# Vision tower: seven of eight first-level index columns picked on TensorE instead of three

## The edit

Seven index columns of level 1 are picked by one-hot products on TensorE, one stays a gather. The index rows are no longer loaded by a transfer that repeats them on all partitions: the index columns are cast to f32 by VectorE and spread over the partitions by transposes on TensorE. The tokenizer weights are loaded ahead of x1. TensorE does the fused weight products before the one-hot products. GpSimd makes its constants before it waits for the indices. VectorE's memsets of qk come after the one-hot comparisons. The order of waits and the banks of PS follow from this.

```diff
@@ -42,6 +42,7 @@
 T1, T2 = 64, 16
 P0, P1, P2 = 3, 12, 48
 HOT = 3
+NH = 7
 X1 = (64 // 2) ** 2 // 128
 ZR = T1 + T2
 NB = H // 4
@@ -171,8 +172,7 @@
 
         x1_sb = hid[:, :, :].rearrange("p f n -> p (f n)").rearrange("p (k n) -> p k n", k=X1)
         hot = [room[:, X1 * 128 * i:X1 * 128 * (i + 1)].rearrange("p (k n) -> p k n", k=X1) for i in range(2)]
-        row_i = flat3[:, 2400:2400 + HOT * 128].bitcast(I32)
-        row_f = flat3[:, 2400 + HOT * 128:2400 + 2 * HOT * 128]
+        idx1_f = flat3[:, 2400:2408]
         n_e, n_p = NEXP * NF * NCLS * B, 2 * NF * 3 * B
         hexp = flat3[:, 0:n_e].rearrange("p (c f t) -> p c f t", c=NEXP, f=NF)
         hcls = flat3[0:NCLS * B, n_e + n_p:n_e + n_p + C]
@@ -202,13 +202,13 @@
         s_vc = sem("s_vc")
         s_wsum = sem("s_wsum")
         s_bw = sem("s_bw")
-        s_row, s_hot = sem("s_row"), sem("s_hot")
+        s_row, s_hot, s_bc = sem("s_row"), sem("s_hot"), sem("s_bc")
         s_fps = sem("s_fps")
         s_fsb, s_zc = sem("s_fsb"), sem("s_zc")
         s_zall = sem("s_zall")
         s_wt = sem("s_wt")
         s_const = sem("s_const")
-        W_STEPS, T_STEPS, Z_STEPS = HOT + 12, HOT + 20, HOT + 30
+        W_STEPS, T_STEPS, Z_STEPS = NH + 12, NH + 20, NH + 30
         s_carrier = sem("s_carrier")
 
         scores, maxed = sems("scores", U), sems("maxed", U)
@@ -306,18 +306,17 @@
             sp.dma_start(idx2_sb[:, :], idx2).then_inc(s_idx, 16)
             sp.dma_start(idx1_sb[:, :], idx1).then_inc(s_idx, 16)
             sp.dma_start(idx0_sb[:, :], idx0).then_inc(s_idx, 16)
-            sp.dma_start(row_i, idx1_row.broadcast_to([128, HOT * 128])).then_inc(s_row, 16)
-            sp.dma_start(x1_sb, x1.rearrange("(k p) n -> p k n", p=128)).then_inc(s_row, 16)
             for dst, src in ((w0_sb, w0), (w1_sb, w1), (w2_sb, w2), (wf_sb, wf),
                              (b012_sb[:, :], b012), (bf_sb[:, :], bf)):
                 sp.dma_start(dst, src).then_inc(s_tw, 16)
+            sp.dma_start(x1_sb, x1.rearrange("(k p) n -> p k n", p=128)).then_inc(s_row, 16)
             sp.dma_start(w_raw[:, :, 0:3 * C], wqkv).then_inc(s_aw, 16)
             sp.dma_start(w_raw[:, :, 3 * C:4 * C], wproj).then_inc(s_aw, 16)
             sp.dma_start(gq_sb[:, :], gqkv.broadcast_to([128, C])).then_inc(s_aw, 16)
             sp.dma_start(gp_sb[:, :], gproj.broadcast_to([128, C])).then_inc(s_aw, 16)
             sp.dma_start(mb2_sb[:, :], mb2.broadcast_to([128, C])).then_inc(s_aw, 16)
 
-            sp.wait_ge(s_fsb, HOT + 1)
+            sp.wait_ge(s_fsb, 1)
             for b in range(B):
                 sp.dma_start(zall[ZR:128, b, :], fused[0:48, 0, :]).then_inc(s_zall, 16)
             sp.dma_start(mw1_sb[:, :, :], mw1).then_inc(s_fw, 16)
@@ -416,13 +415,6 @@
         def _(pool):
             pool.iota(patch_no[:, :], pattern=[[128, X1]], base=0, channel_multiplier=1,
                       allow_small_or_imprecise_dtypes=True).then_inc(s_pool, 1)
-            pool.wait_ge(s_idx, 48)
-            for t in range(2):
-                pool.indirect_dma_start(gath2[:, t, :], None, x2, bass.IndirectOffsetOnAxis(idx2_sb[:, t:t + 1], 0))\
-                    .then_inc(s_g12, 16)
-            for t in range(8 - HOT):
-                pool.indirect_dma_start(gath1[:, t, :], None, x1, bass.IndirectOffsetOnAxis(idx1_sb[:, t:t + 1], 0))\
-                    .then_inc(s_g12, 16)
             pool.memset(ident[:, :], 0.0).then_inc(s_zero, 1)
             pool.memset(identb[:, :], 0.0).then_inc(s_zero, 1)
             pool.wait_ge(s_zero, 2)
@@ -436,6 +428,13 @@
                       allow_small_or_imprecise_dtypes=True).then_inc(s_pool, 1)
             pool.iota(pos[:, :, :], pattern=[[0, 2], [128, NC]], base=0, channel_multiplier=1,
                       allow_small_or_imprecise_dtypes=True).then_inc(s_pool, 1)
+            pool.wait_ge(s_idx, 48)
+            for t in range(2):
+                pool.indirect_dma_start(gath2[:, t, :], None, x2, bass.IndirectOffsetOnAxis(idx2_sb[:, t:t + 1], 0))\
+                    .then_inc(s_g12, 16)
+            for t in range(8 - NH):
+                pool.indirect_dma_start(gath1[:, t, :], None, x1, bass.IndirectOffsetOnAxis(idx1_sb[:, t:t + 1], 0))\
+                    .then_inc(s_g12, 16)
             for j in range(NC * GP):
                 pool.indirect_dma_start(gath0[:, j // GP, j % GP, :], None, x0,
                                         bass.IndirectOffsetOnAxis(idx0_sb[:, j:j + 1], 0)).then_inc(s_g0, 16)
@@ -634,13 +633,13 @@
                     out_t(1, 1)
 
 
-            for i in range(HOT):
-                act.wait_ge(s_fps, i + 1)
-                nc.scalar.copy(gath1[:, 8 - HOT + i, :], PS[:, i, 0:B * P1]).then_inc(s_fsb, 1)
             for k in range(11):
-                act.wait_ge(s_fps, HOT + k + 1)
+                act.wait_ge(s_fps, k + 1)
                 nrow = GP * P0 if k == 0 else 96
-                nc.scalar.copy(fused[0:nrow, k, :], PS[0:nrow, k % 8, 0:C]).then_inc(s_fsb, 1)
+                nc.scalar.copy(fused[0:nrow, k, :], PS[0:nrow, 2 + k % 6, 0:C]).then_inc(s_fsb, 1)
+            for i in range(NH):
+                act.wait_ge(s_fps, 12 + i + 1)
+                nc.scalar.copy(gath1[:, 8 - NH + i, :], PS[:, 2 + i % 5, 0:B * P1]).then_inc(s_fsb, 1)
             for k in range(8):
                 act.wait_ge(s_fps, W_STEPS + k + 1)
                 dst = (x2T if k < 4 else x1T)[:, :, 4 * (k % 4):4 * (k % 4) + 4, :]
@@ -676,18 +675,21 @@
             V = nc.vector
 
             V.memset(ones[:, :], 1.0).then_inc(s_bw, 1)
+            dve.wait_ge(s_idx, 48)
+            V.tensor_copy(idx1_f, idx1_sb[:, :]).then_inc(s_hot, 1)
+            dve.wait_ge(s_tw, 96)
+            V.tensor_copy(b012_wide[:, :, :], b012_sb[:, :].unsqueeze(2).broadcast_to([64, 3, 128])).then_inc(s_bw, 1)
+            dve.wait_ge(s_pool, 1)
+
+            dve.wait_ge(s_bc, 1)
+            for i in range(NH):
+                if i >= 2:
+                    dve.wait_ge(s_fps, 12 + i - 1)
+                V.tensor_tensor(hot[i % 2][:, :, :],
+                                PS[:, i // 4, 128 * (i % 4):128 * (i % 4 + 1)].unsqueeze(1).broadcast_to([128, X1, 128]),
+                                patch_no[:, :].unsqueeze(2).broadcast_to([128, X1, 128]), ALU.is_equal).then_inc(s_hot, 1)
             for q in qk:
                 V.memset(q[96:98, 1, :, :], 1.0)
-
-            dve.wait_ge(s_row, 32)
-            V.tensor_copy(row_f, row_i).then_inc(s_hot, 1)
-            dve.wait_ge(s_hot, 1)
-            dve.wait_ge(s_pool, 1)
-            for i in range(HOT):
-                if i >= 2:
-                    dve.wait_ge(s_fps, i - 1)
-                V.tensor_tensor(hot[i % 2][:, :, :], row_f[:, 128 * i:128 * (i + 1)].unsqueeze(1).broadcast_to([128, X1, 128]),
-                                patch_no[:, :].unsqueeze(2).broadcast_to([128, X1, 128]), ALU.is_equal).then_inc(s_hot, 1)
             V.memset(neg_half[:, :], -0.5)
             for vals in vals2:
                 last = V.memset(vals[:, :, :, D:32], 0.0)
@@ -696,14 +698,11 @@
             for vals in vals2:
                 last = V.memset(vals[:, :, :, D:D + 1], 1.0)
             last.then_inc(s_bw, 1)
-            dve.wait_ge(s_tw, 96)
-            dve.wait_ge(s_bw, 2)
-            V.tensor_copy(b012_wide[:, :, :], b012_sb[:, :].unsqueeze(2).broadcast_to([64, 3, 128])).then_inc(s_bw, 1)
-
-            dve.wait_ge(s_g12, 16 * (10 - HOT))
-            dve.wait_ge(s_fsb, HOT)
+
+            dve.wait_ge(s_g12, 16 * (10 - NH))
             V.tensor_copy(pat2.rearrange("p b (t n) -> p b t n", t=2), gath2.rearrange("p t (b n) -> p b t n", b=B))\
              .then_inc(s_pat, 1)
+            dve.wait_ge(s_fsb, 11 + NH)
             V.tensor_copy(pat1.rearrange("p b (t n) -> p b t n", t=8), gath1.rearrange("p t (b n) -> p b t n", b=B))\
              .then_inc(s_pat, 1)
 
@@ -712,8 +711,8 @@
                 last = V.tensor_reduce(wabs[:, k:k + 1], w_raw[:, :, a:b], AX.XY, ALU.add, apply_absolute_value=True)
             last.then_inc(s_wsum, 1)
 
-            dve.wait_ge(s_fps, W_STEPS)
-            V.tensor_copy(zbias[:, :], PS[:, 3, 0:C]).then_inc(s_vc, 1)
+            dve.wait_ge(s_fps, 12)
+            V.tensor_copy(zbias[:, :], PS[:, 7, 0:C]).then_inc(s_vc, 1)
 
             V.memset(hid[:, :, 0:NCLS], 0.0)
             dve.wait_ge(s_wsum, 2)
@@ -1014,37 +1013,40 @@
                 return T.matmul(o_, l, r, start=first, stop=final)
 
 
-            for i in range(HOT):
-                pe.wait_ge(s_hot, i + 2)
-                if i == 0:
-                    pe.wait_ge(s_row, 32)
-                for k in range(X1):
-                    last = mm(PS[:, i, 0:B * P1], hot[i % 2][:, k, :], x1_sb[:, k, :], k == 0, k == X1 - 1)
-                last.then_inc(s_fps, 1)
+            pe.wait_ge(s_id, 2)
+            pe.wait_ge(s_hot, 1)
+            for i in range(NH):
+                last = T.transpose(PS[:, i // 4, 128 * (i % 4):128 * (i % 4 + 1)],
```

(40 more changed lines are left out.)

## What the kernel has to compute

```python
def _level(x, idx, W, b, p, gp):
    t = x.reshape(Bsz, C, h, p, h, p).transpose(0, 2, 4, 3, 5, 1).reshape(Bsz, h * h, p * p * C)
    t = t[:, idx]
    t = t.reshape(Bsz, h * h // gp, gp * p * p * C)
    return t @ W.T + b
...
outs = [outs[0]] + [_interp_linear(o, n_tokens) for o in outs[1:]]
y = jnp.concatenate(outs, axis=-1)
return y @ Wf.T + bf
...
h = _L0_tok_ref(x, W0, b0, W1, b1, W2, b2, Wf, bf, idx0, idx1, idx2)
h = h + _L0_attn_ref(_layernorm(h, axis=-1), w_qkv, g_qkv, w_proj, g_proj)
h = h + _L0_ffn_ref(_layernorm(h, axis=-1), moe0_W1, ...)
```

## Where the time went without the edit

| what | value |
|---|---|
| median of 3 runs | 508.31 us (507.71 to 520.07) |
| profiled execution, time | 508.39 us |
| profiled execution, span | 506.5 us |
| TensorE busy | 426.8 us (84%) |
| VectorE busy | 340.0 us (67%) |
| GpSimd busy | 197.4 us (39%) |
| time from one gather to the next, late in the start-up (L440) | 1.25 us |
| 32 gathers of the finest level: first start, last start | 14.76 us, 55.87 us |
| GpSimd constants between the gathers (L426 to L437) | 13.08 to 14.58 us |
| first gather starts, on arrival of the indices (L421) | 3.90 us |
| first column picked on TensorE: start, its copy by ScalarE | 11.07 us, 15.68 us |
| other memsets of VectorE (L691 to L697) | 16.85 to 17.93 us |
| two pattern copies of VectorE (L705, L707) | 0.96 and 0.95 us |
| last transfer of the weights of the tokenizer issued | 6.93 us |
| TensorE busy, 40 to 50 us and 50 to 60 us | 0.93 and 0.82 us |
| granted clock, 0 to 40, 40 to 50, 50 to 90 us | 1.00, 0.76, 0.50 |

### Its profile

One profiled execution on the slowest core, in us unless ns is written; L12 is line 12 of the kernel. 1 busy time (PEld: TensorE's weight loads), 2 busy tenths in 40 slices (PEclk: granted clock), 3 DMA queues, 4 the chain that ended last, 5 costly groups with the idle time before them and its releaser, 6 DMA issues.

```text
span 506.5 us, 10315 instructions
## 1 busy us (share of the span) xinstructions
PE 426.8 (84%) x3352; PEld 327.7 (65%) x3352; DVE 340.0 (67%) x956; ACT 277.5 (55%) x495; POOL 197.4 (39%) x252
## 2 busy tenths in 40 slices
PE   1992144695999999999999999999999998988897
PEld 1992122453586778677776868686878667675765
DVE  6461054658687878787878887787978757574432
ACT  1330022172767666776767677767666675756231
POOL 5877314334435252526253434435252515021400
PEclk9997555676899999999999999999999999999999
DMA  7554005415232334435262625252543534200001
GB/s 183 124 135 110 12 1 140 112 56 119 55 86 60 103 103 103 125 78 140 65 164 56 167 86 117 93 125 90 113 113 89 126 83 113 56 2 17 12 4 28
DMA packets 28003, 45.14 MB, mean 89 GB/s; under 512 B 6754, under 2 KB 21912, under 8 KB 27976
## 3 DMA queue, kind: packets, MB, share of 16 engines
q1 hardware_dynamic: 25496, 41.94, 32.8%
q0 software_dynamic: 1424, 2.07, 2.0%
q10 hardware_dynamic: 1056, 0.79, 0.7%
HBM read 30.34 MB, written 12.58 MB: 85 GB/s over the span
## 4 chain that ended last, share of the span: by engine, by line
PE 62%; DVE 14%; POOL 9%; issue 8%; DMA 4%; ACT 1%; SPq 1%; POOLq 0%; DVEq 0%; ACTq 0%
PE PS L1014 57%; POOL gath L440 6%; DVE negmax L830 6%; PE PS L1177 2%; DVE o L874 2%; DMA qk<-shiftT 2%; POOL aw_sb L424 1%; PE PS L1197 1%; PE PS L1287 1%; DVE recip L872 1%; DMA parts<-room 1%; PE PS L1326 1%; DMA qk<-parts 1%; DVE shift L842 1%; POOL i_p L522 1%
## 5 line engine op out<-in xcount | busy, mean ns | idle before, releaser
L830 DVE TENSOR_REDUCE negmax<-PS 128x4 f32<-128x1024 f32 x96 | 116.7, 1219 | 50.5 <-PE PS L1014 50.5
L1014 PE MATMUL PS<-qk 96*128 96x256 bf16 (+1 forms) x768 | 120.9, 283 | 9.2 <-DMA qk<-parts 4.6
L564 ACT ACTIVATE probs<-PS 128x1024 f32<-128x1024 f32 x96 | 96.1, 1020 | 44.0 <-PE PS L1014 43.5
L1014 PE MATMUL PS<-xnT,mw_sb 96*128 96x250 f32 x384 | 94.8, 378 | 11.6 <-DVE o L874 10.9
L1014 PEld LDWEIGHTS PS<-qk 96*128 96x128 bf16 (+1 forms) x768 | 71.9, 100 | 35.9 <-issue 12.2
L1014 PEld LDWEIGHTS PS<-xnT,mw_sb 96*128 96x128 f32 x384 | 67.0, 190 | 20.3 <-issue 13.8
L548 ACT ACTIVATE hid<-PS,mb_sb 128x250 f32<-128x250 f32 x96 | 44.8, 466 | 56.2 <-PE PS L1014 56.2
L1014 PE MATMUL PS<-mw_sb,hid 128*128 128x192 f32 x384 | 73.7, 330 | 0.0
L1014 PEld LDWEIGHTS PS<-mw_sb,hid 128*128 128x128 f32 x384 | 62.1, 190 | 6.7 <-issue 5.8
L1014 PE MATMUL PS<-probs,vals 128*32 128x256 f32 x768 | 52.9, 394 | 0.8 <-ACT probs L564 0.7
L528 POOL TENSOR_TENSOR sc_n<-sc_n,neg_half 128x2 f32<-128x2 f32 x16 | 11.1, 694 | 72.9 <-DVE sc_n L956 72.9
(11 more groups left out here) (175 smaller groups left out, 656.6 us busy)
## 6 DMA issues: line engine op xcount, KB each, us to landing
qk<-parts SPq DMA_DIRECT2D x192, 96.0 KB, 3.0
parts<-room SPq DMA_DIRECT2D x48, 192.0 KB, 3.3
aw_sb<-in_aw SPq DMA_DIRECT2D x20, 288.0 KB
out<-o_sb SPq DMA_DIRECT2D x16, 96.0 KB, 3.5
out<-o_sb SPq DMA_DIRECT2D x16, 91.5 KB
mw_sb<-in_mw SPq DMA_DIRECT2D x2, 576.0 KB
hid<-in_x SPq DMA_DIRECT2D x1, 768.0 KB, 6.7
zall<-aw_sb ACTq DMA_DIRECT2D x2, 384.0 KB
```

Source lines behind the costliest of these rows:

```text
L564: nc.scalar.activation(probs[:, u % 4, :, :, :].rearrange("p a c n -> p (a c n)"), PS[:, 2 * (u % 2):2 * (u % 2) + 2, :].rearrange("p a n ...
L830: V.tensor_reduce(negmax[:, 2 * u:2 * u + 2, :], PS[:, 2 * (u % 2):2 * (u % 2) + 2, :].rearrange("p a (c n) -> p a c n", c=NC), AX.X, ALU. ...
L1014: return T.matmul(o_, l, r, start=first, stop=final)
```

## On the chip

The kernel now needs 2.2% more time.

| | before | after |
|---|---|---|
| executions of the comparison, us | 507.71, 508.31, 520.07, 520.56 | 516.67, 517.40, 521.50, 520.85 |
| profiled execution: time, span | 508.39 us, 506.5 us | 516.67 us, 514.9 us |

The kernel became slower: ratio 1.0218, 95% interval 1.0118 to 1.0318; whether by more than 2% stays open. The two profiled executions, in which TensorE had its full clock at the end of the loop (granted clock 1.00 from 470 to 505 us), differ by 8.4 us of span.

What follows compares the result with a forecast made beforehand. It took the start-up chain on TensorE and VectorE to replace GpSimd's gathers as the bound: picking ends near 33 us, transposes start near 41, zall lands near 60.5, loop starts about 2 us later, giving 510 us, range 503.5 to 514.5.

Steps and rivals of the forecast that it cites:

- TensorE's time for the products ahead of the picks and for the first pick: Start-up on TensorE: slow start of 2 us plus 5.5 us of products, then picked columns at 2.60 us each.
- The gathers set the start of the loop before: Start-up before the change: the loop waits for first-level gathers, with 12 us of slack on TensorE and VectorE.
- GpSimd would be done 6.9 us earlier: GpSimd's start-up: four gathers at 1.25 us each and about 1.9 us of constants go; alone this would give 501.4 us.
- The weights are there at 7.6 us: Start-up transfers: the weights for TensorE's fused products, now done first, are there at 7.6 us.
- A slow start of 2 us, and 5.5 us of products, so picking starts near 15 us: TensorE after the weights arrive: these two terms put the start of picking near 15 us and its end near 33.
- The last one-hot is built near 29.5 us: VectorE in the start-up: it builds the last one-hot only when the fifth column is done, near 29.5 us.
- VectorE's queue then takes 11.5 us to the transposes: Behind the last one-hot: memsets, pattern copies and weight sum delay TensorE's transposes to near 41 us, not 26.85.
- 19.7 us from the transposes to the landing of zall: Start-up from TensorE's transposes on: 19.7 us as before, so zall lands near 60.5 us.
- a dip of a microsecond or two: TensorE's wait in the start-up: a clock dip there could add a microsecond or two.
- The rest follows one to one: From loop start to kernel time: the loop starts about 2 us later, and the kernel is predicted at 510 us.
- The range: Whole kernel: 503.5 to 514.5 us around 510; within 2% 90%, slower by over 2% 7%, faster by over 2% 3%.

## Afterwards

### Why the prediction was wrong

The prediction was 510 us in a range of 503.5 to 514.5; the comparison gave 519.12 us, and the profiled execution 516.67. It had the direction and the mechanism; the start of the loop, which it put about 2 us later, came 11.15 us later. What failed is a term of its sum, TensorE's time for the products ahead of the picks and for the first pick: put at 10.1 us (7.5 and 2.6), it took 15.3 (10.3 and 5.0), as TensorE ran at half pace through nearly all of it.

**The main cause of the slowdown.** The change moved work from GpSimd, which set the start of the loop over the images, to TensorE and VectorE, which had 11 to 12 us of slack there, and it added more than that to them. With the change the loop waits for the last rows of zall and starts at 69.81 us and not at 58.66. Four things make up the added chain. First, the four extra columns: with three columns picked and all else as changed, the loop starts 9.97 us earlier, at 59.84 us. Second, TensorE begins at half pace: with eight extra products ahead of the fused ones the loop starts 6.09 us earlier. Third, VectorE's memsets, copies and weight sum stand behind the last one-hot, and TensorE waits 7.5 us for them: with that work moved into VectorE's idle time the loop starts 8.19 us earlier. Fourth, in that wait TensorE's clock falls, and the transposes behind it take 5.18 us and not 3.70: 1.5 us that are part of those 8.19. The first three, each measured alone, add up to 24.3 us; the slack and the later start are 22.4 us together. The kernel before had a slow first column itself, 4.6 us where 2.9 are had at full pace, and these 1.7 us account for most of the rest. With the second and the third undone together and the seven columns kept, the loop starts at 55.28 us, 3.38 us ahead of the kernel before. That the start carries through to the time is seen in the four profiled executions in which TensorE had its full clock at the end of the loop: starts at 56.72, 58.66, 63.72 and 69.81 us went with spans of 504.0, 506.5, 509.2 and 514.9 us.

Step by step:

- *The gathers set the start of the loop before.* Right. Making the constants first alone moved the start from 58.66 to 56.72 us.
- *GpSimd would be done 6.9 us earlier.* Right in size: its copy of tok_in, where nothing else held it up (in the kernel with extra products and VectorE's work moved), came at 51.26 us and not at 58.25. It was worth nothing in the changed kernel, where zall is later by far.
- *The weights are there at 7.6 us.* They were there at about 8.9 us, 3.5 us behind the issue of the last transfer at 5.40 us: 1.3 us missed.
- *A slow start of 2 us, and 5.5 us of products, so picking starts near 15 us.* This term of the sum is the one that failed most. The fused products took 9.43 us and those of the bias 1.00 us, and picking started at 19.20 us. The slow start of 2 us was taken from the first column of the kernel before and laid once over the whole. But the fused products ran at half pace throughout, and the first column behind them still took 5.0 us and not 2.6: 2.8 us and 2.4 us missed. Behind eight extra products of 128 rows the same fused products took 4.92 us.
- *The last one-hot is built near 29.5 us.* It was ready at 35.85 us, by the three misses just named.
- *VectorE's queue then takes 11.5 us to the transposes.* Right: 11.9 us, with the copy of zbias in it, which the prediction did not list. This was the part of the change that the diff shows least, as the order of a few lines on one engine.
- *19.7 us from the transposes to the landing of zall.* It was 21.1 us to the landing and 22.1 us to the start of the loop, which the prediction set equal. The transposes at low clock cost 1.5 us more, which the prediction had named as a dip of a microsecond or two and left out of the sum. The other 0.9 us is that the loop starts 1.0 us behind the end of the traffic, and the prediction counted only to that end.
- *The rest follows one to one.* Not quite: 2.75 of the 11.15 us came back behind the start, 2.1 of them while the pipeline fills.
- *The range.* The executions of 521.50 and 520.85 us lie above the profiled one by more than 4 us, at a lower mean clock (0.928 against 0.94). They were not traced, so that their excess lies at the end of the loop is argued from other executions of nearly the same kernel, in which just that was seen.

### What to carry to other kernels

When work moves off the engine that sets a point in time, add up the whole chain of the engines that take it over, with the order of their queues: with 5.8 us of memsets moved from behind the last one-hot to the middle of the picks, where VectorE idled, the transposes came 3.6 us earlier. A mean time of one product taken from a busy stretch doesn't hold for a stretch that now comes first, as here 4.92 us became 9.43. And slack is spent before it is seen: with three columns this order started the loop only 1.2 us later than the kernel before, and four columns more cost 9.97 us, nearly the 10.4 us that TensorE works on them. Last, judge a change to the start-up by the start of the loop as well as by the time, as the end of the loop adds up to 13 us of its own.

### What was not expected of the hardware

- TensorE stayed at half pace (1.2 GHz) for some 14 us though its rows show it busy all the time from 8.90 us: 9.43 us of fused products of 64 rows, 1.00 us of the bias, and some 4 of the 5.0 us of the first column of 128 rows, which at full pace took 2.9 us. That the rows were 64 is not shown to be the reason. Before, where a column came first, the pace was full after some 3.5 us, and with eight extra products of 128 rows it was full when the fused products began, 3.5 us behind the start of the extra ones. All this while the granted clock read 1.00.
- Behind the last full image TensorE can run at 1.2 GHz for 20 us in one execution (with VectorE's work moved: granted clock 0.50, 140.4 us from the 16th transposition to the last transfer) and at 2.4 GHz in another (the changed kernel: 127.5 us). That is more than the whole change cost. What starts it was not tried; the work just ahead of it does not tell them apart, as from 475 to 480 us TensorE was busy for 3.17 us in that execution and for 3.18 us in the one of the kernel before, which kept its full clock.
